# Keys projected and split by a job of their own, maxima issued ahead of the scores, and section borders merged into the last attention step, in the first two layers of a four-layer decoder on one core

### Which function is being tuned?

```python
# layer 0; H = 16 heads, HD = 8
h = _layernorm(x, ln1_w, ln1_b)
qkv = (h @ qkv_w + qkv_b).reshape(B, T, 3, H, HD)
q, k, v = [qkv[:, :, i].transpose(0, 2, 1, 3) for i in range(3)]
attn = jnp.einsum('bhtd,bhsd->bhts', q, k) * scale
attn = jnp.where(causal[None, None], neg, attn)
attn = jnp.where(tgt_mask[:, None, None, :], neg, attn)
attn = jax.nn.softmax(attn, axis=-1)
sa = jnp.einsum('bhts,bhsd->bhtd', attn, v).transpose(0, 2, 1, 3).reshape(B, T, C)
x = x + sa @ proj_w + proj_b
h = _layernorm(x, ln2_w, ln2_b)          # cross attention: q of h, k and v of the context
...
x = x + ca @ out_w + out_b
h = _layernorm(x, ln3_w, ln3_b)
x = x + gelu(h @ mlp1_w + mlp1_b) @ mlp2_w + mlp2_b
# layer 1: cross attention of x (no norm ahead of it), added to x after the MLP's norm, then the MLP
# layers 2 and 3: the same three parts with 16 heads of 64
```

### What does the change do?

Keys are projected, copied out and split by jobs of their own (AK, AD), ahead of the queries; the DMA that spreads them waits for the key split alone. At the start, the zeroing of kp4 and ks4 goes from GpSimd to ScalarE (`make_blank`), and the start orders keys before queries. In the self attention steps some maxima (AM) stand before the scores (AX) they alternated with. Steps 15 and 19 become `quad_border`: the close of one section and the opening of the next are woven into the last step. Norm and MLP jobs beside the steps are moved by some places. The semaphore of the spread keys becomes two, by buffer.

```diff
@@ -108,9 +108,9 @@
 PAIRW = 2 * S
 QSTEPS = B * QUADS
 ASTEPS = len(SECTIONS) * QSTEPS
-SLOTTED = ("LNT", "AQ", "AV", "AM", "AT", "AX", "QK", "V", "M", "T", "DEN", "KV", "G", "U", "S", "F", "OUT")
-
-QUAD_FIRST = (0, 16, 20, 24)
+SLOTTED = ("LNT", "AK", "AQ", "AV", "AM", "AT", "AX", "QK", "V", "M", "T", "DEN", "KV", "G", "U", "S", "F", "OUT")
+
+QUAD_FIRST = (0, 16, 20)
 
 
 def deep_order():
@@ -187,11 +187,22 @@
         put("HI", layer, 0)
         put("LO", layer, 0)
 
+    def has_keys(g):
+        return g < QSTEPS or g % QSTEPS < QUADS
+
     def query(g):
         put("AQ", *divmod(g, QSTEPS))
 
+    def key(g):
+        if has_keys(g):
+            put("AK", *divmod(g, QSTEPS))
+
     def split(g):
         put("AS", *divmod(g, QSTEPS))
+
+    def split_key(g):
+        if has_keys(g):
+            put("AD", *divmod(g, QSTEPS))
 
     def most(g, *us):
         for u in us:
@@ -215,54 +226,58 @@
     def quad_self(g, beside):
 
 
-        first, last = g in QUAD_FIRST, g + 1 in QUAD_FIRST
-        ahead = not last and g + 2 not in QUAD_FIRST
+        first, ahead = g in QUAD_FIRST, g + 2
         ms = range(6) if g + 1 < QSTEPS else (0, None, 1, None, None, None)
 
         def extra(place):
             for job in beside.get(place, ()):
                 put(*job)
 
-        def gap(k):
+        def big(k):
             if ms[k] is not None:
                 most(g + 1, ms[k])
-            score(g, k)
-
-        gap(0)
-        gap(1)
+
+        big(0)
+        score(g, 0)
+        big(1)
+        score(g, 1)
         if not first:
             weigh(g - 1, QT - 1)
             divide(g - 1)
         extra("start")
-        gap(2)
-        if ahead:
-            query(g + 2)
-        gap(3)
+        key(ahead)
+        big(2)
+        score(g, 2)
+        big(3)
         weigh(g, 0)
+        split_key(ahead)
+        score(g, 3)
         if not first:
             project(g - 1)
         extra("mid")
-        gap(4)
+        query(ahead)
+        big(4)
+        big(5)
+        score(g, 4)
         weigh(g, 1)
-        if ahead:
-            split(g + 2)
-        gap(5)
+        split(ahead)
+        score(g, 5)
+        turn(g + 1)
         weigh(g, 2)
-        turn(g + 1)
         extra("end")
 
     def quad_cross(g, beside):
 
 
-        first, last = g in QUAD_FIRST, g + 1 in QUAD_FIRST
-        split_next = not last and g + 2 not in QUAD_FIRST
-        ask_next = split_next and g + 3 not in QUAD_FIRST
+        first = g in QUAD_FIRST
+        split_next = g + 2 < ASTEPS and g + 2 not in QUAD_FIRST
+        ask_next = split_next and g + 3 < ASTEPS and g + 3 not in QUAD_FIRST
 
         def extra(place):
             for job in beside.get(place, ()):
                 put(*job)
 
-        if not last:
+        if g + 1 < ASTEPS:
             most(g + 1, 0, 1)
         score(g, 0)
         score(g, 1)
@@ -272,43 +287,65 @@
             divide(g - 1)
         extra("start")
         if split_next:
+            split_key(g + 2)
             split(g + 2)
-        if not last:
+        if g + 1 < ASTEPS:
             turn(g + 1)
         if not first:
             project(g - 1)
         extra("mid")
         if ask_next:
+            key(g + 3)
             query(g + 3)
         weigh(g, 0)
         extra("end")
 
-    def quads_open(g, *between):
-
-        query(g)
-        split(g)
-        if g == 0:
-            put("AV", 0, 0)
+    def quad_border(g, layer, b, beside):
+
+
+        def extra(place):
+            for job in beside.get(place, ()):
+                put(*job)
+
+        score(g, 0)
+        score(g, 1)
+        divide(g - 1)
+        extra("start")
+        project(g - 1)
+        put("LNT", layer, 2, b)
+        key(g + 1)
         query(g + 1)
-        for job in between[:1]:
-            put(*job)
-        most(g, *range(6 if g < QSTEPS else 2))
-        for job in between[1:]:
-            put(*job)
+        split_key(g + 1)
         split(g + 1)
-        turn(g)
-        if g:
-            query(g + 2)
-
-    def quads_close(g, b):
+        weigh(g, 0)
+        key(g + 2)
+        query(g + 2)
         divide(g)
+        extra("mid")
+        split_key(g + 2)
+        split(g + 2)
+        most(g + 1, 0, 1)
         project(g)
-        put("AA", g // QSTEPS, b)
+        put("AA", g // QSTEPS, g // QUADS % B)
+        turn(g + 1)
+        key(g + 3)
+        query(g + 3)
+        extra("end")
 
     norm(0, 1, 0)
     put("MASKS", 0)
     put("LNT", 0, 1, 0)
-    quads_open(0)
+    key(0)
+    split_key(0)
+    query(0)
+    split(0)
+    key(1)
+    split_key(1)
+    put("AV", 0, 0)
+    query(1)
+    most(0, *range(6))
+    split(1)
+    turn(0)
     beside = {
         0: {"start": [("LS", 0, 1, 1)], "mid": [("LR", 0, 1, 1)], "end": [("LZ", 0, 1, 1)]},
         1: {"mid": [("LNT", 0, 1, 1)]},
@@ -316,32 +353,31 @@
         4: {"mid": [("AA", 0, 0), ("LS", 0, 2, 0)], "end": [("LR", 0, 2, 0)]},
         5: {"start": [("LZ", 0, 2, 0)], "mid": [("LNT", 0, 2, 0)], "end": [("AV", 1, 0)]},
         6: {"mid": [("AV", 2, 0)]},
-        7: {"end": [("AQ", 1, 2)]},
+        7: {"end": [("AK", 1, 2), ("AQ", 1, 2)]},
         8: {"mid": [("AA", 0, 1), ("LS", 0, 2, 1)]},
         9: {"start": [("LR", 0, 2, 1)], "mid": [("LZ", 0, 2, 1), ("LNT", 0, 2, 1)]},
-        12: {"mid": [("AA", 1, 0), ("LS", 0, 3, 0)], "end": [("LR", 0, 3, 0), ("LZ", 0, 3, 0)]},
-        13: {"mid": [("LNT", 0, 3, 0)], "end": [("F", 0, 0, 0), ("F", 0, 1, 0)]},
+        12: {"mid": [("AA", 1, 0), ("LS", 0, 3, 0)], "end": [("LR", 0, 3, 0)]},
+        13: {"start": [("LZ", 0, 3, 0), ("LNT", 0, 3, 0)], "mid": [("F", 0, 0, 0)], "end": [("F", 0, 1, 0)]},
         14: {"mid": [("OUT", 0, 0)]},
-        15: {"end": [("LNT", 1, 2, 0)]},
-        16: {"start": [("LZ", 0, 3, 1)], "mid": [("LNT", 0, 3, 1)]},
-        17: {"start": [("F", 0, 0, 1)], "mid": [("F", 0, 1, 1)]},
+        15: {"end": [("LS", 0, 3, 1)]},
+        16: {"start": [("LR", 0, 3, 1)], "mid": [("LZ", 0, 3, 1)], "end": [("LNT", 0, 3, 1)]},
+        17: {"start": [("F", 0, 0, 1)], "end": [("F", 0, 1, 1)]},
         18: {"mid": [("OUT", 0, 1)]},
-        19: {"end": [("LNT", 1, 2, 1)]},
-        20: {"start": [("LZ", 1, 3, 0)], "mid": [("LNT", 1, 3, 0)]},
-        21: {"start": [("F", 1, 0, 0)], "mid": [("F", 1, 1, 0)]},
-        22: {"mid": [("OUT", 1, 0)], "end": [("LS", 2, 1, 0)]},
-        23: {"start": [("LR", 2, 1, 0), ("LZ", 2, 1, 0)], "mid": [("LNT", 2, 1, 0)]},
+        19: {"end": [("LS", 1, 3, 0)]},
+        20: {"start": [("LR", 1, 3, 0)], "mid": [("LZ", 1, 3, 0)], "end": [("LNT", 1, 3, 0)]},
+        21: {"start": [("F", 1, 0, 0)], "end": [("F", 1, 1, 0)]},
+        22: {"start": [("OUT", 1, 0)], "mid": [("LS", 2, 1, 0)], "end": [("LR", 2, 1, 0)]},
+        23: {"start": [("LZ", 2, 1, 0)], "mid": [("LNT", 2, 1, 0)]},
     }
     for g in range(ASTEPS):
-        (quad_self if g < QSTEPS else quad_cross)(g, beside.get(g, {}))
-        if g == 15:
-            quads_close(g, 1)
-            quads_open(16, ("LS", 0, 3, 1), ("LR", 0, 3, 1))
-        if g == 19:
-            quads_close(g, 0)
-            quads_open(20, ("LS", 1, 3, 0), ("LR", 1, 3, 0))
+        if g + 1 in QUAD_FIRST:
+            quad_border(g, 1, 0 if g == 15 else 1, beside[g])
+        else:
+            (quad_self if g < QSTEPS else quad_cross)(g, beside.get(g, {}))
+    divide(23)
     open_layer(2)
-    quads_close(23, 1)
+    project(23)
+    put("AA", 2, 1)
     norm(1, 3, 1)
     put("M", 2, 0, 0)
     put("M", 2, 0, 1)
@@ -750,15 +786,13 @@
                 i = keys_no(sec, s)
                 sp.wait_ge(k_split, i + 1)
                 if i == 0:
-                    sp.wait_ge(blank, 3)
-                if i == QSTEPS:
-                    sp.wait_ge(zeroed, ZEROED)
+                    sp.wait_ge(blank, 3 + QUADS)
                 width = T if sec == 0 else B * SP_
                 home = kp4[:, s % 3] if sec == 0 else ks4[:, s]
                 for j in range(4):
                     r = slice(j * ROWS, (j + 1) * ROWS)
                     sp.dma_start(home[r, j, 0:width].bitcast(F32),
-                                 k4[r, i % 2, 0:width].bitcast(F32)).then_inc(keys_spread, 16)
+                                 k4[r, i % 2, 0:width].bitcast(F32)).then_inc(keys_spread[i % 2], 16)
 
             for s in range(QSTEPS):
                 spread_keys(0, s)
@@ -797,11 +831,8 @@
             for j in range(4):
                 pool.memset(mask_sel[0:1, ROWS * j + ROW_MASK:ROWS * j + ROW_MASK + 1], 1.0).then_inc(made, 1)
             pool.memset(mneg4[:], 0.0).then_inc(made, 1)
-            for i in range(3):
-                pool.memset(kp4[:, i].bitcast(F32), 0.0).then_inc(blank, 1)
-            pool.memset(ks4[:].bitcast(F32), 0.0).then_inc(zeroed, 1)
             pool.memset(vc4[:], 0.0).then_inc(zeroed, 1)
-            pool.wait_ge(zeroed, 2)
+            pool.wait_ge(zeroed, 1)
             pool.memset(vc4[:, :, :, HS:H * VW:VW], 1.0).then_inc(zeroed, 1)
```

(98 more changed lines are left out.)

### What does the profiler show before the change?

How to read it: one execution, slowest core, us unless ns; L and a number is a source line. 1 busy time by engine, 2 the same in 40 slices (tenths; PEclk the granted TensorE clock), 3 DMA queues, 4 the chain that set the end, 5 groups by cost and what they waited for, 6 DMA issues and landing times.

```text
span 1125.1 us, 13821 instructions
## 1 busy us (share of the span) xinstructions
PE 936.4 (83%) x5276; PEld 568.9 (51%) x5276; DVE 676.9 (60%) x1204; ACT 453.7 (40%) x622; POOL 380.6 (34%) x268
## 2 busy tenths in 40 slices
PE   2788887775877689999999968768999999998777
PEld 1555554343544445555445567535555545456664
DVE  6665765555564466666655487544666675656763
ACT  2234345333542244444454433314444444443331
POOL 5124121000010046555444533202655544444320
PEclk9789899787987799999999989879999999998899
DMA  5000000000300020000000031000000000000000
GB/s 190 12 20 17 12 13 6 31 1 6 109 0 1 10 57 1 1 1 1 1 1 1 1 112 30 1 0 1 1 1 1 1 1 1 1 1 1 1 1 19
DMA packets 14301, 18.73 MB, mean 17 GB/s; under 512 B 1851, under 2 KB 11164, under 8 KB 14108
## 3 DMA queue, kind: packets, MB, share of 16 engines
q1 hardware_dynamic: 14236, 17.85, 5.3%
HBM read 14.58 MB, written 0.52 MB: 13 GB/s over the span
## 4 chain that ended last, share of the span: by engine, by line
PE 65%; DVE 24%; issue 5%; ACT 5%; POOL 1%; DMA 0%; DVEq 0%; POOLq 0%; ACTq 0%
PE st L980 10%; PE oacc L996 10%; PE work L937 5%; PE work L954 4%; DVE mneg L1598 3%; DVE mneg L1653 3%; PE work L944 3%; PE oacc L1017 3%; PE oacc L1224 3%; PE oacc L1236 2%; PE work L1247 2%; PE oacc L1087 2%; PE work L1257 2%; DVE peak L1535 1%; PE work L1101 1%
## 5 line engine op out<-in xcount | busy, mean ns | idle before, releaser
L1653 DVE TENSOR_REDUCE mneg<-work 128x2 f32<-128x1024 f32 x128 | 156.1, 1223 | 99.2 <-PE work L954 99.0
L861 POOL TENSOR_TENSOR psum<-psum,probs 128x1024 f32<-128x1024 f32 x64 | 151.1, 2361 | 67.1 <-ACT probs L1350 64.1
L1350 ACT ACTIVATE probs<-st 128x1024 f32<-128x1024 f32 x128 | 131.1, 1024 | 102.8 <-PE st L980 102.8
L861 POOL TENSOR_TENSOR psum<-probs 128x1024 f32<-128x1024 f32 x32 | 76.1, 2379 | 198.5 <-ACT probs L1350 198.5
L996 PE MATMUL oacc<-probs,v 128*64 128x512 f32 x512 | 138.8, 621 | 0.0
L872 POOL TENSOR_TENSOR x_res<-x_res,rows 128x512 f32<-128x512 f32 x20 | 25.8, 1289 | 201.1 <-DVE z L1497 200.9
L1649 DVE TENSOR_TENSOR lo<-work,hi 128x1024 fp32r<-128x1024 f32 x32 | 39.2, 1225 | 78.8 <-ACT hi L1405 78.7
L1598 DVE TENSOR_REDUCE mneg<-work 128x8 f32<-128x616 f32 (+4 forms) x57 | 52.4, 932 | 47.6 <-PE work L1160 23.7
L1394 ACT ACTIVATE probs<-work 77x1024 f32<-77x1024 f32 (+3 forms) x50 | 46.6, 938 | 82.3 <-PE work L1196 81.9
L954 PE MATMUL work<-hi 64*128 64x512 f32 x256 | 64.9, 504 | 5.9 <-DVE lo L1649 4.1
L937 PE MATMUL work<-hT,wa 128*128 128x512 f32 x128 | 65.3, 634 | 1.2 <-DVE rden L1526 0.9
(11 more groups left out here) (222 smaller groups left out, 1942.3 us busy)
## 6 DMA issues: line engine op xcount, KB each, us to landing
kp<-k SPq DMA_DIRECT2D x32, 64.0 KB, 2.0
wa<-wts_in SPq DMA_DIRECT2D x2, 832.0 KB, 6.5
wb<-wts_in SPq DMA_DIRECT2D x1, 1344.0 KB, 11.7
rows<-rows_in SPq DMA_DIRECT2D x1, 896.0 KB, 6.6
w_l3m<-wts_in SPq DMA_DIRECT2D x1, 768.0 KB, 4.5
w_l2m<-wts_in SPq DMA_DIRECT2D x1, 768.0 KB, 4.2
ks<-k SPq DMA_DIRECT2D x32, 19.5 KB, 1.8
x_res<-x_in SPq DMA_DIRECT2D x2, 256.0 KB, 4.1
```

The source lines that it names most:

```text
L861: pool.tensor_tensor(total, one, probs2[:, u], ALU.add).then_inc(pair_added, 1)
L1350: act.activation(probs2[:, u], st[:, :, :], ACT.Exp, scale=HB ** -0.5).then_inc(st2_taken, 1)
L1653: dve.tensor_reduce(mneg[:, u, 0:HB + 1:HB], w[:, :, :], AX.X, ALU.max, negate=True).then_inc(work_free[it.slot], 1)
```

### How long did it take before?

| | before |
|---|---|
| median of 3 runs | 1126.36 us (1123.97 to 1126.36) |
| profiled execution | 1126.92 us, span 1125.1 us |
| TensorE matmul busy | 936.4 us (83%) |
| VectorE busy | 676.9 us (60%) |
| ScalarE busy | 453.7 us (40%) |
| GpSimd busy | 380.6 us (34%) |

### What happened to the run time?

New time over old: 0.9542, so faster.

The changed kernel takes 1073.54 us (median of 4 runs, 1071.63 to 1076.99), against 1125.51 us before (median of 4): ratio 0.9542, 95% interval 0.9518 to 0.9566, so some 52 us faster. The profiled execution took 1071.67 us, span 1069.8 us.

A forecast was written before the change was run, and what follows sets the result against it. The prediction took chains across engines, not a busy engine, to bound the kernel where the change acts. It summed 5 + 5.5 (start) + 18 (borders) + 1 (self attention steps) = 29.5 us saved, so 1097 us, range 1084 to 1112.

The forecast's parts named there:

- the self attention steps: Eight self attention steps: the key job's extra work slot and the maxima ahead should about cancel, 1 us saved.
- the section borders: Steps 15 and 19: woven border step takes 14 us instead of 23.0, 9 us saved, 18 us with both.
- the start: Kernel start, up to the second spread keys: 5 us from moving the zeroing plus 5.5 us from projecting keys first.
- the zeroing: At the start: zeroing key tiles on ScalarE, ended near 12 us, removes VectorE's 6.49 us stall; 5 us saved.
- keys first: At the start: one query projection and one pair of copies fewer ahead of the first key DMA, 2 us saved.
- the second wait: At the start: TensorE's wait for the second spread keys, until 41.73 us, mostly goes; 3.5 us saved.
- Layers 2 and 3: The later layers keep their work; no saving expected there.
- The rival: Slower, chance 0.05: key job's slot waits add 19 us, ScalarE's zeroing takes back 5, borders save 3 each; 1134 us.

### Why was the prediction wrong: the self attention steps were counted at 1 us saved and gave 22.8?

The forecast was 1097 us, in a range of 1084 to 1112; measured were 1073.54 us against 1125.51. The direction held, the total for the section borders came out, the start was counted 4 us too low, and one term failed, which alone put the time outside the range.

**The step that failed: the self attention steps.** The prediction let the key job's extra work slot and the maxima issued ahead of the scores cancel, 1 us saved. The stretch of these eight steps went from 141.10 to 114.75 us, 26.3 us saved. A wait for keys that ends at 41.77 us lies in it, which the prediction counted under the start; from there on, 137.72 us became 114.96, so 22.8 us stand against its 1 us. This is the main cause of the outcome. The prediction had seen the wait for spread keys at the start (until 29.06 and 41.73 us) but took it as a matter of the start. The keys were split at the end of each step and needed at the start of the next: from the end of the split four DMA issues take 2.4 us, and each lands about 1.9 us after it is issued, so TensorE waited at six of the seven changes of step too, 0.45 to 1.3 us each, with "issue" as the only releaser named. Starting the key job and its split about half a step earlier removes that. With only the keys put back late, the kernel took 1102.1 us, 28.6 us more than the changed kernel, and TensorE waited 17.8 us for keys where the changed kernel does not wait. With the alternation of maxima and scores and the old places of the query job and the turn put back, it took 1085.7 us, 12.1 us more; with both, 1099.7 us, 26.2 us more. So the early keys are what the gain hangs on: without them the stretch is no shorter than before the change (141.98 us in the old order, 143.85 in the new one, 141.10 before). With them it is 126.04 us in the old order, 15.1 us less, of which 3.6 belong to the start, and the new order takes up to 11.3 us more; with late keys the order is worth nothing, as TensorE then ends each step in the same wait. How much of the first part is the landing alone is open: with both put back, TensorE also waited 9.1 us ahead of the query projection for a work slot, which it did with neither part put back alone.

**Why the waits cost more than their length.** In the old self steps TensorE's granted clock was 0.88 in the mean, in the new ones 0.99: part of the old stretch ran at the lower level, 1.2 GHz, after TensorE had stood idle (1.70 and 1.27 us ahead of one such piece, which ran at 0.50 for some 6 us). Of the 26.3 us, 16.3 are idle time and 10.1 are matmuls that became shorter. But the clock given back alone is worth less than that. Two matmuls that nothing reads, placed in the wait for late keys, brought the clock of the stretch from 0.88 to 0.97 and the other matmuls from 118.9 to 108.6 us, while the stretch shrank by only 4.6 us, and the kernel by 4.3 us, which is not clear of noise. From the second turn of maxima to the end of the stretch, where both matmuls stand in a wait, it was 6.0 us: the other matmuls took 9.9 us less, and the time without them grew by 3.9 us. Faster matmuls reach the next wait earlier, and what they wait for does not come earlier by as much; that reading fits the numbers and was not tested further. So 23.3 of the 29.3 us that late keys add there stay at a high clock. The prediction had no term for the waits at every step nor for the clock.

**The start: right in its causes, 4 us too small.** Counted were 5 us for the zeroing, 2 us for keys first ahead of the first DMA and 3.5 us for the second wait, 10.5 us. Up to the first maxima of step 1, behind both waits, 14.6 us were gained. The zeroing gave 7.3 us up to the first turn of maxima: moving it back to GpSimd made the kernel 7.6 us slower, and brought a VectorE operation on 128x4 elements back from 0.17 to 6.38 us. Keys first gave 3.7 us up to there, and the second wait (3.72 us) went whole, worth 3.6 us. The prediction thought that ScalarE's zeroing would hold hT to near 12 us; it ended at 10.05, as ScalarE starts with it at 2.10 instead of waiting for the first DMAs. The Trainium skill ("SBUF — State Buffer", section "Who interferes with whom") says that a tensor_scalar of VectorE can enter a mode that contends with GpSimd for a shared pair of ports, and that the loser blocks for the other's whole instruction. The trace agrees that the operation is held while GpSimd clears tiles and not while ScalarE does (0.17 us), but not in length: the 6.38 us reach across several GpSimd instructions, of which the longest takes about 1.8 us (three in 5.28 us). That it is the ports is the page's account; the runs show only which engine's clearing holds VectorE.

**The borders: the total came out, by luck.** Counted were 9 us for each, 18 us. From the turn of step 8 to the second pair of layer 2 the trace shows 17.2 us less, and with borders and neighbouring jobs as before the kernel took 1089.6 us, 16.1 us more. But the prediction gave the woven border 14 us from maxima to maxima, and it takes 19.8 (from 23.0) at the second and 20.0 (from 25.3) at the first. Measured between the turns, the two borders gave 12.6 us; the rest came from the steps around them and from the way into layer 2 (3.5 us), which the prediction did not count.

**Layers 2 and 3: right.** From the second pair of layer 2 to the end, 730.9 and 730.2 us.

**The rival (slower, 1134 us).** It priced the key job's turn of the work slots at two waits of 1.2 us in each step, 19 us. In the changed kernel TensorE has no such wait, neither ahead of the key projection nor ahead of the query projection. In the kernel with the old order and the key job beside the query job the wait is there, 9.1 us in eight waits, and from the second turn of maxima to the end of the stretch that kernel took 125.6 us against 121.6 before the change. So the rival's mechanism exists, at about 4 us in that kernel. Either the early key job or the new order is enough to avoid it: with only one of the two put back, the query projection does not wait for VectorE.

The Trainium skill ("DMA: Bandwidth & Descriptors", section "Anatomy of one DMA — SWDGE (gpsimd) path") gives a fixed cost of about 2 us for one DMA, most of it the receipt of the last write; these DMAs come from SyncE's queue and took 1.7 to 2.0 us from issue to landing in the kernel before, which agrees in size. The 2.4 us of issuing ahead of the last landing might be cut by issuing the four from more than one engine; no run tried that.

### What carries over to other kernels?

Where an engine waits again and again by a microsecond with no releaser named, look for a DMA issued shortly before: follow the split, the issues and the landing, and count the wait once for every step, not only where it is longest. Start such a transfer by a job of its own as early as its input allows, and only then tune the order of the rest: here the new order was worth nothing while every step ended in the same wait. A change in two parts is to be tried with each part alone and with both: here the parts cost 28.6 and 12.1 us undone alone, and 26.2 us together. And when a total comes back to within a microsecond, compare it piece by piece: with both parts undone, 3.2 us less in the first step hid 4.0 us more in the others.

### What was not expected of the hardware?

- Raising the granted clock from 0.88 to 0.97 shortened the matmuls of seven attention steps by 9.9 us but the time by only 6.0 us; the time without useful matmuls grew by 3.9 us.
- A VectorE operation on 4 elements in each of 128 partitions took 6.38 us while GpSimd cleared one tile after another (three of 128x2048, four of 128x624, one of 128x1088), and 0.17 us while ScalarE cleared the first three.
- ScalarE cleared 3 x 2048 columns in 5.51 us, 0.90 ns for a column, about as fast as GpSimd (5.28 us).
